# Two-layer graph attention, 64 graphs on one core: the loads of x and adj and the store of y move from SP's queue to ACT's

## The chip, the cores and the metric

The kernel runs on one core of a Trainium2 chip. The metric is the device time of one execution in microseconds (us), lower is better; the time given for a kernel is the median of its runs.

## What is computed

64 graphs of 256 nodes with 512 features pass through two layers. Both start from a layer norm with ReLU and add their result to their input.

```
h  = relu(layernorm(x));  Wh = h @ W
e  = leaky(Wh@a1 [i] + Wh@a2 [j]);  e = where(adj > 0, e, -9e15)
x1 = x + leaky(softmax(e, axis=1) @ Wh)

h  = relu(layernorm(x1));  q, k, v = h @ Wq + bq, h @ Wk + bk, h @ Wv + bv   # 8 heads of 64
p  = softmax(where(adj > 0, q @ k^T / 8, -1e9))
y  = x1 + relu((p @ v) @ Wo + bo)
```

x is (64, 256, 512) float32, adj is (64, 256, 256) int32, y has the shape of x. Every large product is taken as three float16 products (high part times high part, and the two cross products with the remainders), so most operands exist twice, as "hi" and "lo".

## The kernel before

Each engine runs its own hand-written loop, `body(i)` for i = 0 to 69, and semaphores order the engines against each other. In pass i an engine works on up to five graphs at once: the layer norm and the first projection of graph i-1 and i-2, the mixing of graph i-2, the second layer's norm and q/k products of graph i-3, its scores of graph i-4, and its output projection of graph i-5. All products but the scores go into four PSUM banks, `pj`, that are handed out in the fixed order `PJ_ORDER`; a product takes its bank when the one four places earlier has been evicted by DVE or ACT.

TensorE (PE) goes in each pass through: probabilities times v (`PV0`, `PV1`), the transposed scores terms (`ZT`), scores half 1, `WH0`, `V0`, `WH1`, `V1`, `Q0`, `K0`, `AT0` (first half of the mixing, from `p0_hi`/`p0_lo` and `wh_hi`/`wh_lo`), `WO0` (output projection, from `ot`), scores half 0, `WO1`, `AT1`, `Q1`, `K1`, `S`.

One chain of other engines' work matters for the texts below. x of graph g is loaded into `x_in` (two buffers). DVE takes its statistics (`stats_of(0, g, r)`, L765) and, after other work, the norm's terms (`norm_terms`, L776 and L777); POOL turns them into a factor (`norm_factors`, L327) and then works down its list without a branch: a probability remainder (L365), the mask from `adj_in` (`mask_of`, L335), `o_head` and `o_remainder` (L372, L376), `p0_head` (L351), another probability remainder, and `p0_remainder` (L355), which writes the `p0_lo` that `AT0` of PE reads. (The profile writes `p_lo` for `p0_lo`, since it leaves buffer numbers out.)

SP issues every DMA: five kinds of DMA transposes (`pt`, `h1t`, `ot`, `maskt`, `h0t`), the loads of x and adj, the store of y, and at the start the weights. Its queue is in order, and an issue that waits holds what is behind it. `load_x(g)` overwrites the buffer of graph g-2 and so waits until that graph has been normalised (`hn_done`) and added (`x1_done`, written by POOL's `residual`, L360). `load_adj(g)` waits for `mask_done`, `store_y(g)` for `y_done`.

Of the kernel before, what the change touches and what calls it, by code (L numbers as in the profile page):

```python
# [39 lines left out]
def need(eng, sem, value):  # L40

    if value > 0:
        eng.wait_ge(sem, value)


def build(nc, x, adj, w_gat, a_gat, wq, bq, wk, bk, wv, bv, wo, bo, out):
# [9 lines left out]
    def live(g):  # L56
        return 0 <= g < B

    with ExitStack() as ctx:
# [123 lines left out]
        x1_done = sem("x1_done")  # L183
# [33 lines left out]

        @block.sync
        def _(sp):
            def load_x(g):  # L220
                need(sp, hn_done[0], 2 * (g - 1))
                need(sp, x1_done, 2 * (g - 1))
                sp.dma_start(x_in[g % 2][:], x_rows[g]).then_inc(x_loaded[g % 2], 16)

            def load_adj(g):
                need(sp, mask_done, g)
                sp.dma_start(adj_in[:], adj_rows[g]).then_inc(adj_loaded, 16)

            def load_weight(m):
                sp.dma_start(w_raw[m], w_dram[m].rearrange("(c p) n -> p c n", p=P)).then_inc(w_loaded[m], 16)  # L230

            def transpose_h0(g):
                sp.wait_ge(h_lo_done[0], g + 1)
                need_product(sp, "WH1", g - 2)
                need_product(sp, "S", g - 2)
                sp.dma_start_transpose(h0t[g % 2][:].rearrange("p t r c q -> p (t r c) q"),
                                       h_parts[0][:].rearrange("p t n -> p (t n)")).then_inc(h0t_landed[g % 2], 16)

            def transpose_h1(g):
                sp.wait_ge(h_lo_done[1], g + 1)  # L240
                for step in H1_STEPS:
                    need_product(sp, step, g - 2)
                if g < 2:
                    sp.wait_ge(w_lo_done, 3)
                sp.dma_start_transpose(h1t[:, g % 2].rearrange("p t r c q -> p (t r c) q"),
                                       h_parts[1][:].rearrange("p t n -> p (t n)")).then_inc(h1t_landed[g % 2], 16)

            def transpose_mask(g):
                sp.wait_ge(mask_done, g + 1)
                if g:  # L250
                    need_evicted(sp, "ZT", g - 1)
                sp.dma_start_transpose(maskt[:].rearrange("p r t q -> p (r t) q"),
                                       mask[g % 4][:].rearrange("p r n -> p (r n)")).then_inc(maskt_landed, 16)

            def transpose_p(g, u):
                k = 4 * g + u
                sp.wait_ge(p_lo_done, k + 1)
                need_product(sp, "PV0", g - 1)
                need_product(sp, "PV1", g - 1)
                if g == 0:  # L260
                    sp.wait_ge(w_lo_done, 5)
                sp.dma_start_transpose(pt[:, u].rearrange("p t j k q -> p (t j k) q"),
                                       p_parts[k % 2][:].rearrange("p t n -> p (t n)")).then_inc(pt_landed[u], 16)

            def transpose_o(g):
                sp.wait_ge(o_lo_done, g + 1)
                need_product(sp, "WO0", g - 1)
                need_product(sp, "WO1", g - 1)
                sp.dma_start_transpose(ot[:].rearrange("p t r c q -> p (t r c) q"),
                                       o_parts[:].rearrange("p t n -> p (t n)")).then_inc(ot_landed, 16)  # L270

            def store_y(g):
                sp.wait_ge(y_done, 2 * (g + 1))
                sp.dma_start(out_rows[g], y_out[:]).then_inc(y_stored, 16)

            def load_attention():
                load_weight("gat")
                a_bcast = a_gat.rearrange("(s d) one -> one s d", s=2).to_broadcast([P, 2, D])
                sp.dma_start(a_rows[:], a_bcast).then_inc(a_loaded, 16)

            def load_biases():
                with nc.allow_non_contiguous_dma(reason="three bias vectors, once"):
                    for m, b in (("q", bq), ("k", bk), ("v", bv)):
                        sp.dma_start(bias_raw[m][:], b.rearrange("(c p) -> p c", p=P)).then_inc(bias_loaded, 16)
                sp.dma_start(bo_rows[:], bo.rearrange("(one d) -> one d", one=1).to_broadcast([P, D])).then_inc(bias_loaded, 16)

            def body(i):
                if live(i - 4):
                    transpose_p(i - 4, 0)
                if live(i - 3):  # L290
                    transpose_h1(i - 3)
                if live(i - 4):
                    transpose_p(i - 4, 1)
                if live(i - 5):
                    transpose_o(i - 5)
                if live(i - 1):
                    transpose_mask(i - 1)
                if live(i):
                    load_adj(i)
                if live(i - 4):  # L300
                    transpose_p(i - 4, 2)
                    transpose_p(i - 4, 3)
                if live(i - 1):
                    transpose_h0(i - 1)
                if live(i):
                    load_x(i)
                if i == 0:
                    load_attention()
                    load_weight("q")
                if i == 1:  # L310
                    load_weight("k")
                    load_weight("v")
                    load_weight("o")
                    load_biases()
                if live(i - 5):
                    store_y(i - 5)

            for i in range(B + PASSES_BEHIND):
                body(i)
            sp.wait_ge(y_stored, 16 * B)  # L320
# [260 lines left out]

        @block.scalar
        def _(act):
            def product(step, g):
                need_product(act, step, g)
                return pj[:, bank(step, g), :]
# [97 lines left out]
            def body(i):  # L684
                if live(i - 5):
                    p_head(i - 5, 3)
                if live(i - 4):
                    qk_head(i - 4, "q", 0)
                    qk_head(i - 4, "k", 0)
                if live(i - 3):  # L690
                    mix_leaky(i - 3, 0)
                if live(i - 4):
                    exps(i - 4, 0, 0)
                if live(i - 3):
                    mix_leaky(i - 3, 1)
                if live(i - 4):
                    exps(i - 4, 0, 1)
                    p_head(i - 4, 0)
                    qk_head(i - 4, "q", 1)
                    exps(i - 4, 1, 0)  # L700
                    qk_head(i - 4, "k", 1)
                if live(i - 3):
                    normalise(1, i - 3, 0)
                    normalise(1, i - 3, 1)
                if i == 3:
                    bv_head()
                if live(i - 4):
                    exps(i - 4, 1, 1)
                if live(i - 2):
                    z_leaky(i - 2)  # L710
                if live(i - 4):
                    p_head(i - 4, 1)
                if live(i - 2):
                    z_exp(i - 2)
                if live(i - 4):
                    exps(i - 4, 2, 0)
                if live(i - 2):
                    wh_head(i - 2, 0)
                if live(i - 4):
                    exps(i - 4, 2, 1)  # L720
                    v_head(i - 4, 0)
                    p_head(i - 4, 2)
                if live(i - 2):
                    p0_scaled(i - 2)
                if live(i - 4):
                    exps(i - 4, 3, 0)
                if live(i - 1):
                    normalise(0, i - 1, 0)
                if live(i - 4):
                    v_head(i - 4, 1)  # L730
                if live(i - 1):
                    normalise(0, i - 1, 1)
                if i == 1:
                    weight_head("gat")
                    wa_head()
                    weight_head("q")
                if i == 2:
                    weight_head("k")
                    weight_head("v")
                    weight_head("o")  # L740
                if live(i - 4):
                    exps(i - 4, 3, 1)
                if live(i - 2):
                    wh_head(i - 2, 1)
# [249 lines left out]
```

## Time and profile before

| | us |
|---|---|
| median of 3 runs | 2329.18 (2328.78 to 2331.96) |
| the profiled execution, own time | 2329.82 |
| its span in the profile | 2328.0 |
| PE busy | 2260.9 (97%) |
| POOL, ACT, DVE busy | 1646.5, 1568.6, 1290.7 |

The span runs from the first to the last instruction; 1.8 us of the execution's time lie outside it. An engine is busy when an instruction of it executes; waiting and DMA issuing by its sequencer don't count.

### The profile page before, as it was taken

To read this page: it belongs to the slowest core of one execution; us is meant where nothing else is said; L and a number is where in the kernel's file an instruction comes from. 1 tells how busy PE (TensorE), PEld (TensorE's weight loads), DVE (VectorE), ACT (ScalarE), POOL (GpSimd) and SP (SyncE) were. 2 spreads that over 40 slices of the span, in tenths; PEclk is the share of its full clock that TensorE was granted. 3 is DMA by queue.
4 is the path that set the end of the run, shared out by engine and by line. 5 is a ranking of instruction groups with operands and counts; after the bars stand their busy time and mean duration, and the time that the engine had idled before them with its cause. 6 is when DMAs were issued, how large, how long until landed. Compare 5 with 4: busy or idle time off the path is not lost.

```text
span 2328.0 us, 60540 instructions
## 1 busy us (share of the span) xinstructions
PE 2260.9 (97%) x21900; PEld 1481.6 (64%) x21900; DVE 1290.7 (55%) x5147; ACT 1568.6 (67%) x4040; POOL 1646.5 (71%) x1225
## 2 busy tenths in 40 slices
PE   2999999999999999999999999999999999999996
PEld 1666666666666666666666666666666666666664
DVE  4555655555556556556556456456556555555553
ACT  3767667667667677676676676676676676676662
POOL 4677777676776776776776776776777777777762
PEclk8999999999999999999999999999999999999998
DMA  5576786776667677677677767767767767767654
GB/s 167 113 152 137 153 152 137 150 151 144 146 148 149 140 155 145 139 153 148 141 151 153 141 147 152 146 145 150 149 137 154 153 136 154 154 136 149 147 112 107
DMA packets 1023688, 337.14 MB, mean 145 GB/s; under 512 B 971424, under 2 KB 987808, under 8 KB 1023392
## 3 DMA queue, kind: packets, MB, share of 16 engines
q1 hardware_dynamic: 1023392, 333.27, 69.0%
q8 instruction: 177, 2.90, 0.5%
q14 instruction: 119, 0.97, 0.1%
HBM read 56.37 MB, written 33.55 MB: 39 GB/s over the span
## 4 chain that ended last, share of the span: by engine, by line
PE 93%; POOL 2%; issue 1%; DVE 1%; DMA 1%; ACT 1%; SPq 0%; POOLq 0%; DVEq 0%; ACTq 0%
PE pj L427 28%; PE pj L428 28%; PE pj L429 28%; PE lg L513 8%; PE pj L468 1%; DMA x_in<-in_x_dram 1%; DMA ot<-o_parts 1%; PE pj L456 1%; POOL p_parts L365 1%; PE pj L458 0%; POOL o_parts L376 0%; POOL x L360 0%; DVE y_out L874 0%; POOL o_parts L372 0%; DVE stats L765 0%
## 5 line engine op out<-in xcount | busy, mean ns | idle before, releaser
L660 ACT ACTIVATE p_exp<-scores_neg,negmax 128x256 f32<-128x256 f32 x1024 | 507.8, 498 | 268.4 <-DVE negmax L829 265.1
L365 POOL TENSOR_TENSOR p_parts<-p_exp,p_parts 128x1024 f16<-128x1024 f32 x256 | 546.5, 2135 | 21.7 <-ACT p_parts L669 21.6
L360 POOL TENSOR_TENSOR x<-mixed,x_in 128x512 f32<-128x512 f32 x128 | 160.1, 1272 | 360.1 <-DVE y_out L858 347.5
L829 DVE CUSTOM_DVE_ANT_0 scores_neg<-lg,mask 128x256 f32<-128x256 f32 x1024 | 387.2, 420 | 0.4 <-issue 0.3
L756 DVE TENSOR_TENSOR wh_lo<-pj,wh_hi 128x512 f16<-128x512 f32 x128 | 87.8, 686 | 388.8 <-ACT wh_hi L602 388.8
L345 POOL TENSOR_TENSOR h_parts<-hn,h_parts 128x1024 f16<-128x1024 f32 x128 | 272.8, 2131 | 10.3
L427 PE MATMUL pj<-h1t,w_hi_q 128*128 128x256 f16 x1024 | 279.2, 273 | 0.9 <-DMA h1t<-h_parts 0.8
L429 PE MATMUL pj<-h1t,w_lo_q 128*128 128x256 f16 x1024 | 279.1, 273 | 0.0
L428 PE MATMUL pj<-h1t,w_hi_q 128*128 128x256 f16 x1024 | 279.1, 273 | 0.0
L427 PE MATMUL pj<-h1t,w_hi_k 128*128 128x256 f16 x1024 | 279.1, 273 | 0.0
L429 PE MATMUL pj<-h1t,w_lo_k 128*128 128x256 f16 x1024 | 279.1, 273 | 0.0
L428 PE MATMUL pj<-h1t,w_hi_k 128*128 128x256 f16 x1024 | 279.1, 273 | 0.0
L669 ACT ACTIVATE p_parts<-p_exp 128x1024 f16<-128x1024 f32 x256 | 269.4, 1052 | 4.9 <-DMA pt<-p_parts 2.8
L327 POOL TENSOR_TENSOR rstd<-var_eps,neg_half 128x2 f32<-128x2 f32 x128 | 92.1, 719 | 233.0 <-DVE var_eps L777 233.0
L853 DVE SCALAR_TENSOR_TENSOR y_out<-pj,out_bias 128x512 f32<-128x512 f32 x128 | 88.5, 692 | 272.1 <-PE pj L429 272.1
L427 PE MATMUL pj<-w_hi_o,ot 128*128 128x512 f16 x512 | 195.3, 381 | 11.6 <-DMA ot<-o_parts 11.6
L427 PE MATMUL pj<-w_hi_gat,h0t 128*128 128x512 f16 x512 | 196.4, 384 | 0.0
L428 PE MATMUL pj<-w_lo_gat,h0t 128*128 128x512 f16 x512 | 195.6, 382 | 0.3 <-issue 0.3
L429 PE MATMUL pj<-w_hi_gat,h0t 128*128 128x512 f16 x512 | 195.4, 382 | 0.0
L428 PE MATMUL pj<-w_lo_o,ot 128*128 128x512 f16 x512 | 194.6, 380 | 0.0
L429 PE MATMUL pj<-w_hi_o,ot 128*128 128x512 f16 x512 | 194.6, 380 | 0.0
L427 PE MATMUL pj<-w_hi_v,h1t 128*128 128x512 f16 x512 | 194.1, 379 | 0.0
(115 smaller groups left out, 6283.3 us busy)
## 6 DMA issues: line engine op xcount, KB each, us to landing
x_in<-in_x_dram SPq DMA_DIRECT2D x64, 512.0 KB, 4.2
out_dram<-y_out SPq DMA_DIRECT2D x64, 512.0 KB, 5.1
adj_in<-in_adj_dram SPq DMA_DIRECT2D x64, 256.0 KB, 3.3
pt<-p_parts SPq DMA_TRANSPOSE x256, 3.9
p_exp<-in_L_gnn_W_dram SPq DMA_DIRECT2D x1, 1024.0 KB, 7.5
scores_neg<-in_L_gnn_Wq_dram SPq DMA_DIRECT2D x1, 1024.0 KB, 10.4
maskt<-mask SPq DMA_TRANSPOSE x64, 2.5
h0t<-h_parts SPq DMA_TRANSPOSE x64, 4.4
```

The source lines that it names most:

```text
L327: pool.tensor_tensor(rstd[ln][:], var_eps[ln][:], neg_half[:], ALU.pow).then_inc(rstd_done[ln], 1)
L345: pool.tensor_tensor(h_parts[ln][:, 1, :], hn[ln][:].rearrange("p r d -> p (r d)"), h_parts[ln][:, 0, :], ALU.subtract).then_inc(h_lo_done ...
L360: pool.tensor_tensor(x1[g % 3][:, r, :], mixed[:, r, :], x_in[g % 2][:, r, :], ALU.add).then_inc(x1_done, 1)
L365: pool.tensor_tensor(p_parts[k % 2][:, 1, :], p_exp[:, k % 2, :, :].rearrange("p j n -> p (j n)"), p_parts[k % 2][:, 0, :], ALU.subtract). ...
L427: pe.matmul(dst, s_hi, m_hi, start=(i == 0), stop=False)
L428: pe.matmul(dst, s_hi, m_lo, start=False, stop=False)
L429: last = pe.matmul(dst, s_lo, m_hi, start=False, stop=(i == len(pairs) - 1))
L513: last = pe.matmul(lg[:, u % 2, j, r * N:(r + 1) * N], qq[h, u, r * P:(r + 1) * P], kk[h, u, :], start=(n == 0), stop=(n == 2))
L660: last = act.activation(p_exp[:, k % 2, s, :], scores_neg[:, k % 2, s, :], ACT.Exp, bias=negmax[:, k % 2, s:s + 1], scale=-1.0, accum_out= ...
L669: act.activation(p_parts[k % 2][:, 0, :], p_exp[:, k % 2, :, :].rearrange("p j n -> p (j n)"), ACT.Copy).then_inc(p_hi_done, 1)
L829: last = dve.tensor_tensor_reduce(out=scores_neg[:, k % 2, s, :], in0=lg[:, k % 2, j, r * N:(r + 1) * N], in1=mask[g % 4][:, r, :], scale= ...
L853: dve.scalar_tensor_tensor(out=y_out[:, r, :], in0=pj[:, bank(f"WO{r}", g), :], scalar=1 / WS ** 2, in1=out_bias[:], op0=ALU.mult, op1=ALU ...
```

## The change

Three functions move, unchanged, from SP's program into ACT's, and so onto ACT's own DMA queue. Their places in the pass change too: x of graph g is now asked for in ACT's pass g+1, after the fourth group of exponentials, instead of at the end of SP's pass g; y of graph g in pass g+6 instead of at the end of pass g+5; adj of graph g at the end of ACT's pass g, instead of in the middle of SP's.

```
         @block.sync
         def _(sp):
-            def load_x(g): ...
-            def load_adj(g): ...
-            def store_y(g): ...
@@ def body(i) of SP
                 if live(i - 1):
                     transpose_mask(i - 1)
-                if live(i):
-                    load_adj(i)
                 if live(i - 4):
                     transpose_p(i - 4, 2)
                     transpose_p(i - 4, 3)
                 if live(i - 1):
                     transpose_h0(i - 1)
-                if live(i):
-                    load_x(i)
...
-                if live(i - 5):
-                    store_y(i - 5)

         @block.scalar
         def _(act):
+            def load_x(g):
+                need(act, hn_done[0], 2 * (g - 1))
+                need(act, x1_done, 2 * (g - 1))
+                act.dma_start(x_in[g % 2][:], x_rows[g]).then_inc(x_loaded[g % 2], 16)
+
+            def load_adj(g):
+                need(act, mask_done, g)
+                act.dma_start(adj_in[:], adj_rows[g]).then_inc(adj_loaded, 16)
+
+            def store_y(g):
+                act.wait_ge(y_done, 2 * (g + 1))
+                act.dma_start(out_rows[g], y_out[:]).then_inc(y_stored, 16)
@@ def body(i) of ACT
                     exps(i - 4, 0, 1)
+                if live(i - 6):
+                    store_y(i - 6)
+                if live(i - 4):
                     p_head(i - 4, 0)
                     qk_head(i - 4, "q", 1)
                     exps(i - 4, 1, 0)
+                if live(i - 1):
+                    load_x(i - 1)
+                if live(i - 4):
                     qk_head(i - 4, "k", 1)
...
                 if live(i - 1):
                     normalise(0, i - 1, 1)
+                if live(i):
+                    load_adj(i)
                 if i == 1:
                     weight_head("gat")
```

SP's instructions of a full pass before, from the transposes of the last probabilities to `load_adj` (what each waits for stands in brackets):

```order
L262 DMA_TRANSPOSE pt<-p_parts 128x16x128 [waits pj_ready,p_lo_done] x2
L236 DMA_TRANSPOSE h0t<-h_parts 128x16x128 [waits pj_ready,h_lo_done0]
L223 DMA x_in<-in_x_dram 128x2x512 [waits x1_done,hn_done0]
L274 DMA out_dram<-y_out 128x2x512 [waits y_done]
L262 DMA_TRANSPOSE pt<-p_parts 128x16x128 [waits pj_ready,p_lo_done]
L245 DMA_TRANSPOSE h1t<-h_parts 128x16x128 [waits pj_ready,h_lo_done1]
L262 DMA_TRANSPOSE pt<-p_parts 128x16x128 [waits pj_ready,p_lo_done]
L269 DMA_TRANSPOSE ot<-o_parts 128x16x128 [waits pj_ready,o_lo_done]
L252 DMA_TRANSPOSE maskt<-mask 128x4x128 [waits pj_free0,mask_done]
L227 DMA adj_in<-in_adj_dram 128x2x256 [waits mask_done]
```

SP keeps the seven transposes in that order and has nothing else in a pass. ACT's instructions at the place where y and x now stand, in a full pass of the changed kernel:

```order
L624 ACTIVATE mixed<-pj 128x512 [waits x1_done,pj_ready]
L654 ACTIVATE p_exp,p_sum<-scores_neg,negmax 128x256 [waits p_inv_done,p_lo_done,masked_done]
L654 ACTIVATE p_exp,p_sum<-scores_neg,negmax 128x256
L576 DMA out_dram<-y_out 128x2x512 [waits y_done]
L663 ACTIVATE p_parts<-p_exp 128x1024 [waits pt_landed2,exp_done]
L636 ACTIVATE q_hi<-pj,bias_q 128x256 [waits pj_ready,lg_ready]
L636 ACTIVATE q_hi<-pj,bias_q 128x256
L654 ACTIVATE p_exp,p_sum<-scores_neg,negmax 128x256 [waits p_lo_done,masked_done]
L654 ACTIVATE p_exp,p_sum<-scores_neg,negmax 128x256
L568 DMA x_in<-in_x_dram 128x2x512 [waits x1_done,hn_done0]
L636 ACTIVATE k_hi<-pj,bias_k 128x256 [waits pj_ready,lg_ready]
```

Before, the same rows stood there without the two DMAs (L624, L654, L663 and L636 here are L630, L660, L669 and L642 of the profile before). At the start of the program ACT's rows now are:

```order
L572 DMA adj_in<-in_adj_dram 128x2x256
L568 DMA x_in<-in_x_dram 128x2x512
L591 ACT_TABLE_LOAD [waits x_loaded0]
L591 ACTIVATE hn<-x_in,shift,rstd 128x512 [waits shift_done0]
L591 ACTIVATE hn<-x_in,shift,rstd 128x512 [waits x_loaded0,shift_done0]
L572 DMA adj_in<-in_adj_dram 128x2x256 [waits mask_done]
L668 ACTIVATE w_hi_gat<-p_exp 128x2048 [waits w_loaded_gat]
L672 ACTIVATE wa_parts<-wa 128x4x2 [waits wa_summed]
```

The second load of adj, with its wait for the first mask, now stands ahead of the first weight's high part; SP's first issue is now the load of that weight.

## Rows read from the trace of the kernel before

**Rows 1.** The page: busy us and share of the span, by engine.

```profile
PE 2260.9 (97%) x21900; PEld 1481.6 (64%) x21900; DVE 1290.7 (55%) x5147; ACT 1568.6 (67%) x4040; POOL 1646.5 (71%) x1225
```

**Rows 2.** 140:2250: length, busy us of PE, PEld, DVE, ACT, POOL; clock, DMA share, GB/s.

```profile
140.00:2250.00 2110.00, 2106.21 (x20515) 1383.67 (x20513) 1186.46 (x4788) 1458.15 (x3778) 1532.52 (x1135) 1.00 0.71 146
```

**Rows 3.** One full pass on SP's queue: start us, us, what it issues.

```profile
1057.91 0.37 SPq L223 DMA_DIRECT2D x_in<-in_x_dram  x1
1058.34 0.46 SPq L274 DMA_DIRECT2D out_dram<-y_out  x1
...
1075.72 1.56 SPq L269 DMA_TRANSPOSE ot<-o_parts  x1
```

**Rows 4.** The same pass on POOL, DVE and PE: start, us, what, [idle before <-releaser].

```profile
1055.34 2.50 POOL L360 TENSOR_TENSOR x<-mixed,x_in 128x512 f32<-128x512 f32 x2 [5.32 <-DVE y_out L858]
1061.98 0.70 DVE L765 BATCH_NORM_STATS2 stats<-x_in 128x6 f32<-128x512 f32 x1 [0.41 <-DMA x_in<-in_x_dram]
1067.32 0.69 POOL L327 TENSOR_TENSOR rstd<-var_eps,neg_half 128x2 f32<-128x2 f32 x1 [1.78 <-DVE var_eps L777]
1078.29 1.17 POOL L355 TENSOR_TENSOR p_lo<-p,p_hi 128x512 f16<-128x512 f32 x1
1080.11 0.38 PE L427 MATMUL pj<-wh_hi,p_hi 128*128 128x512 f16 x1
1081.40 0.38 PE L427 MATMUL pj<-w_hi_o,ot 128*128 128x512 f16 x1
```

**Rows 5.** The pass before it, where x landed late: SP, DVE, POOL, PE.

```profile
1022.17 0.37 SPq L223 DMA_DIRECT2D x_in<-in_x_dram  x1
1027.53 0.69 DVE L765 BATCH_NORM_STATS2 stats<-x_in 128x6 f32<-128x512 f32 x1 [1.71 <-DMA x_in<-in_x_dram]
1043.59 1.16 POOL L355 TENSOR_TENSOR p_lo<-p,p_hi 128x512 f16<-128x512 f32 x1
1044.25 0.27 PE L429 MATMUL pj<-h1t,w_lo_k 128*128 128x256 f16 x1
1045.01 0.38 PE L427 MATMUL pj<-wh_hi,p_hi 128*128 128x512 f16 x1 [0.48 <-DVE q_lo L812]
```

**Rows 6.** DVE's waits for x, whole span: total us, times, longest us.

```profile
DVE stats L765 <- DMA x_in<-in_x_dram: 46.9, 59, 5.2
```

**Rows 7.** ACT in the pass of rows 4, around the new places.

```profile
1055.48 0.50 ACT L660 ACTIVATE p_exp<-scores_neg,negmax 128x256 f32<-128x256 f32 x1
1056.11 1.06 ACT L669 ACTIVATE p_parts<-p_exp 128x1024 f16<-128x1024 f32 x1
...
1058.58 0.49 ACT L660 ACTIVATE p_exp<-scores_neg,negmax 128x256 f32<-128x256 f32 x1
1058.98 0.19 ACT L660 ACTIVATION_READ_ACCUMULATOR p_exp<-scores_neg,negmax 128x1 f32 x1
1059.80 0.84 ACT L642 ACTIVATE k_hi<-pj,bias_k 128x256 f16<-128x256 f32 x2 [0.63 <-PE pj L429]
```

**Rows 8.** Wait instructions of ACT's sequencer in 1059:1061: count, ns, first and last start.

```profile
L595 ACTq EVENT_SEMAPHORE  x2: 38/38/38, 1059.9 to 1060.3; - x2
```

**Rows 9.** From issue to landing: x in 75:79, where no store follows it; adj, ot in 1075:1080.

```profile
x_in<-in_x_dram SPq DMA_DIRECT2D x1, 512.0 KB, 3.4
adj_in<-in_adj_dram SPq DMA_DIRECT2D x1, 256.0 KB, 3.3
ot<-o_parts SPq DMA_TRANSPOSE x1, 3.9
```

**Rows 10.** The start of the program: SP, DVE, POOL, ACT.

```profile
1.23 0.46 SPq L223 DMA_DIRECT2D x_in<-in_x_dram  x1
5.21 1.29 DVE L765 BATCH_NORM_STATS2 stats<-x_in 128x6 f32<-128x512 f32 x2 [5.21 <-DMA x_in<-in_x_dram]
8.19 1.93 POOL L335 TENSOR_SCALAR mask<-adj_in 128x512 bf16<-128x512 int32 x1
9.57 1.89 ACT L674 ACTIVATE w_hi_gat<-p_exp 128x2048 f16<-128x2048 f32 x1
```

More of the change, by code:

```diff
@@ L219, in _ @@
         def _(sp):
[L220 to L227, printed above, removed]
             def load_weight(m):
@@ L270, in transpose_o @@
                                        o_parts[:].rearrange("p t n -> p (t n)")).then_inc(ot_landed, 16)
-            def store_y(g):
-                sp.wait_ge(y_done, 2 * (g + 1))
-                sp.dma_start(out_rows[g], y_out[:]).then_inc(y_stored, 16)
             def load_attention():
```

## Prediction

> **What bounds the kernel now.** I read the page first: PE is busy 97% of the span, every other engine at most 71% [rows 1]. Then the stretches, to see where PE's idle time lies: from 140 to 2250 us PE is busy 2106.21 of 2110.00 us [rows 2]. So in the full passes only 3.8 us are idle, and the rest of its 67 us of idle time (2328.0 - 2260.9) is in the filling and the draining of the pipeline. A change that takes work from SP has nothing to win in the full passes but those 3.8 us. The question is what it can lose: how close behind PE the other engines run.
>
> For that I followed one pass from the load of x. SP issues it at 1057.91 [rows 3], 0.07 us after POOL's `residual` ends (1055.34 + 2.50 = 1057.84), which frees the buffer [rows 4]. DVE is idle for 0.41 us until x has landed, starts the statistics at 1061.98, POOL gets the norm's terms and starts `rstd` at 1067.32 and from there works without a pause down to `p_lo`, which ends at 1079.46; PE's `AT0` needs it and starts at 1080.11 with no idle time before it [rows 4]. One pass earlier x landed later: issued at 1022.17, DVE idle for 1.71 us, `p_lo` over at 1044.75, and `AT0` starts at 1045.01 after an idle time of PE [rows 5]. The profile puts that idle time down to `q_lo`; the start 0.26 us behind the end of `p_lo` says that it was `p_lo`, and 0.26 us is then the least distance between the two.
>
> This gives the slack. In the pass in time `AT0` began 0.65 us after `p_lo`, 0.39 more than that least distance. Its chain from the statistics to the end of `p_lo` took 17.48 us (1079.46 - 1061.98), in the late pass only 17.22 (1044.75 - 1027.53), so another 0.26 is absorbed on the way. x could have come 0.65 us later; **PE stands still for whatever DVE's wait for x exceeds 0.41 + 0.65 = 1.06 us**. Check: in the late pass 1.71 - 1.06 = 0.65. The row says 0.48 of idle time, but it counts from the end of a matmul row of 0.27 us (1044.25) [rows 5], and such rows overlap the next one in an unbroken run; the two agree within that overlap.
>
> How much of the 1.06 is used up already: DVE waits for x 59 times, 46.9 us in all, the longest 5.2 [rows 6]; the longest is the very first load (5.21 [rows 10]). The other 58 wait 0.72 us in the mean. The mean slack is 0.34 us a pass. That is the bound I work with: PE first, and 0.34 us behind it the chain x, DVE, POOL, `AT0`.
>
> **Part 1, x is issued later.** ACT reaches the new place after the fourth exponentials, whose last pieces start at 1058.58 and 1058.98 and end at 1059.17 [rows 7]. How early the DMA issues depends on ACT's sequencer. It does run ahead of its engine: it dealt with waits at 1059.9 and 1060.3 [rows 8] while `k_hi` (1059.80, 0.84 us) executed [rows 7]. Early end: the issue follows about 0.15 us behind the start of the last exponential, at 1058.7 to 1058.8, 0.8 us later than SP. Late end: it waits until the engine is empty, and the store of y ahead of it has done so too and cost its 0.46 us [rows 3]; then 1059.17 + 0.46 = 1059.6, 1.7 us later. I take 0.95, near the early end, because rows 8 show the sequencer ahead. Both waits of the load are over by then: the residuals end at 1057.84, and the normalising of the older graph was in the pass before.
>
> **Part 2, x travels alone.** Before, y was issued 0.43 us behind x [rows 3]; now it goes about 3 us ahead of it. Issue to DVE's start is 4.07 us in the pass in time (1061.98 - 1057.91); a load with no store behind it landed in 3.4 [rows 9]. So the relief lies between 0 and 0.7 us; I take 0.25, since the passes' transposes and other traffic stay.
>
> Together DVE's mean wait becomes 0.72 + 0.95 - 0.25 = 1.42 us, 0.36 above 1.06. Times 58 that is 21 us, of which some 4 us are in the time already [rows 2]: **+17 us**. Early end with full relief: 0.72 + 0.8 - 0.7 is less than before, 0 to -4 us. Late end without relief: 0.72 + 1.7 - 1.06 = 1.36, times 58, less 4: +75 us.
>
> **Part 3, ACT's own time.** Three issues a pass; two of them took SP 0.37 and 0.46 us [rows 3], and adj's I take like them. The store of y falls where ACT waits for its own exponentials anyway (`p_parts` starts at 1056.11), the load of x ahead of `k_hi`, where ACT is idle for 0.63 us waiting for PE [rows 7]. Without that cover they would delay `k_hi` by some 0.2 us. Nothing waits for y: POOL's residual at 1055.34 was itself released by y's result [rows 4], so `y_done` is there before ACT comes to the store. I cost this at nothing.
>
> **Part 4, adj.** It goes out at the end of ACT's normalising, which is close to where SP issues `ot` (1075.72); before, it followed 3 us behind. `ot` takes 3.9 us to land [rows 9], at 1079.6, and PE reads it at 1081.40 [rows 4]: 1.8 us of slack, of which 0.3 to 0.4 go to part 1. adj's 256 KB land in 3.3 us when issued behind transposes [rows 9]; x needs 3.4 for twice as much, so little of that is moving bytes, and I put the delay of `ot` under 1 us: nothing. Upper bound: all 3.3 us, 1.5 over what is left; that is a rival below.
>
> The Trainium skill (DMA: Bandwidth & Descriptors, "Queues, rings and completion order") says that each DMA engine takes turns between the queue rows, packet by packet, where one row alone is served in order. By that rule adj no longer stands behind `ot` but beside it. It speaks against the change and is the mechanism of that rival; no row here has two data queues at once, so the trace neither confirms nor denies it.
>
> **Part 5, the start.** The second load of adj now stands ahead of `w_hi_gat` on ACT and waits for the first mask, which ends at 10.12 (8.19 + 1.93), while `w_hi_gat` began at 9.57 [rows 10]: with the issue's 0.5 us it starts at 10.6 to 10.7, +1.1 us. x(0) used to go out at 1.23 ahead of the weights and was there at 5.21 [rows 10]; now 1 MB of weight travels beside it, which could cost up to 2 us more. Everything up to PE's first product hangs on that weight. Between +1 and +3 us I take **+2**. The end of the program issues its last store as soon as y is done, as before: 0.
>
> **Sum** against the profiled execution's 2329.82: + 17 + 2 = 2348.8. That execution lies 0.6 above the median of 2329.18, so 2348.2; I say 2349.
>
> **The rivals.**
> - *The new wait stays inside the slack.* The issue is at the early end and the relief large, so DVE's wait stays under 1.06 us in most passes. For it: rows 8. Against: the mean slack of 0.34 is less than half of the 0.8 us by which even an early issue is late. Steady part 0 to +3, start +1 to +2: 2330 to 2334.
> - *ACT issues DMAs only when its engine is empty, or more slowly than SP.* For it: no row has a DMA on ACT. Against: rows 8. x is then 1.4 to 1.7 us later: 0.72 + 1.4 - 0.25 - 1.06 = 0.81, times 58, less 4, is +43; the upper end +75. With the start 2374 to 2407.
> - *adj delays `ot`.* It decides from 1.5 us of delay on. At 3.3 us the loss would be 1.8 a pass, at 2 us 0.5: +30 to +100 us. Against it stands the small size of adj.
> - *Faster.* x travels without y, lands in 3.4 us, and the issue on ACT comes as early as 1058.3 (the sequencer two instructions ahead). From an issue less than about 0.35 us late with 0.7 of relief on, the 3.8 us of idle time vanish: 2326. Against: SP already issued x 0.07 us after the buffer was free, so an issue on ACT cannot be earlier, and the start costs 1 to 3 us.
>
> **How the numbers follow.** 0.2% of 2329 is 4.7 us, about what a measurement of this kernel can tell from no change. Forecast (+8 to +35 us, 2338 to 2365) 0.45; inside the slack 0.24; the late issue 0.20; `ot` 0.07; faster 0.04. Slower takes the first, third and fourth: 0.72; same 0.24; faster 0.04. The likeliest is 2349; its own range is 2338 to 2365. For 8 in 10 the range reaches down into the second case, to 2330, and up into the third, to 2392.
>
> **What would show it.** In the profile after, DVE's wait for x should be about 1.3 to 1.5 us in the mean instead of 0.72, the period of a full pass about 35.4 us instead of 35.10 (1080.11 - 1045.01), `AT0` should begin 0.26 us after `p_lo` in nearly every pass, and PE should be idle for about 20 us more between 140 us and the draining. ACT's issue of x should start 0.8 to 1.1 us behind the end of the residuals. Part 4 is wrong if PE is idle before the product of `ot`; part 5 if `w_hi_gat` starts before 10.6. The prediction is wrong if x is issued less than 0.5 us or more than 1.4 us later than before against the residuals, or if it lands in much less or more than 3.8 us.

## The result, and the profile after

| | before | after |
|---|---|---|
| median, us (5 runs each) | 2328.78 (2328.58 to 2331.96) | 2339.55 (2337.43 to 2343.45) |
| ratio to before | | 1.0047 [1.0034, 1.006] |
| profiled execution: own time, span | 2329.82, 2328.0 | 2338.4, 2336.6 |

The changed kernel is slower by 10.8 us in the medians and by 8.6 in the two profiled spans. The forecast of 2349 said slower and its range holds the time, but little more than half of the expected 20 us came, and they lie elsewhere than forecast.

First the page and the full passes of the changed kernel, against [rows 1, 2]: busy us and share by engine, then the DMA queues with packets, MB and share.

```profile
PE 2263.5 (97%) x21900; PEld 1481.2 (63%) x21900; DVE 1295.9 (55%) x5147; ACT 1566.7 (67%) x4040; POOL 1645.0 (70%) x1225
...
q1 hardware_dynamic: 971168, 249.37, 55.9%
q10 hardware_dynamic: 52224, 83.90, 11.0%
```

```profile
140.00:2250.00 2110.00, 2105.79 (x20512) 1383.30 (x20510) 1191.26 (x4791) 1454.97 (x3776) 1533.82 (x1137) 1.00 0.69 147
```

There are two queues with data now: the transposes and weights in q1, and 84 MB of x, adj and y in q10. PE is busy 2105.79 us of the 2110, before 2106.21. In this stretch PE lost 0.4 us, 0.9 by the table below: **the full passes lost under 1 us where I had forecast 17**. The loss must be in the filling or the draining.

Three times of PE cut the span. The first is the start of its first product. The second and third are `AT1`'s first product for the 4th and for the 62nd graph, which are 58 passes apart and bound what I call the steady part. For the changed kernel these are the following rows (before: 21.06, 138.22 and 2179.19).

```profile
25.90 0.16 PE L435 MATMUL pj<-wa_parts,h0t 128*128 128x4 f16 x1 [25.90 <-DVE wa_parts L881]
...
145.51 0.38 PE L408 MATMUL pj<-wh_hi,p_hi 128*128 128x512 f16 x1
...
2187.38 0.38 PE L408 MATMUL pj<-wh_hi,p_hi 128*128 128x512 f16 x1
```

The same was done for every run below. There is one profile for each kernel; the profiled executions of e1, e3, e4 and e6 were the slowest of their eleven, by 4.0, 1.4, 4.8 and 2.3 us over the medians that stand with the experiments. The full passes are the same program in after, e1 and e2, and their steady parts differ by 2.0 us: so far a single steady part can be trusted. "Steady" without any wait would be 58 x 35.10 = 2035.8 us (35.10 is the period of the prediction). The wait is DVE's mean wait for x over the 58 steady passes; landings are medians from issue to landing.

| profile | span | PE's first | start, to AT1 of 4th | steady | tail | wait for x | x lands | ot lands |
|---|---|---|---|---|---|---|---|---|
| before | 2328.0 | 21.06 | 138.22 | 2040.97 | 148.8 | 0.70 | 4.20 | 3.77 |
| after | 2336.6 | 25.90 | 145.51 | 2041.87 | 149.2 | 0.22 | 3.54 | 4.61 |
| e1 | 2335.5 | 21.49 | 142.77 | 2043.89 | 148.8 | 0.30 | 3.61 | 4.61 |
| e2 | 2332.9 | 21.14 | 141.19 | 2043.11 | 148.6 | 0.31 | 3.63 | 4.62 |
| e3 | 2328.0 | 21.11 | 142.28 | 2036.93 | 148.8 | 0.31 | 3.62 | 3.76 |
| e4 | 2335.7 | 21.08 | 141.49 | 2045.84 | 148.4 | 0.73 | 4.29 | 4.65 |
| e5 | 2325.5 | 21.23 | 140.90 | 2036.36 | 148.2 | 0.31 | 3.67 | 3.75 |
| e6 | 2328.6 | 21.14 | 141.31 | 2036.41 | 150.9 | 0.12 | 3.58 | 3.77 |
| e7 | 2338.7 | 20.98 | 138.73 | 2052.64 | 147.3 | 1.32 | 3.64 | 3.78 |
| e8 | 2404.3 | 21.26 | 142.25 | 2112.14 | 149.9 | 2.28 | 3.73 | 3.76 |
| e9 | 2325.5 | 20.82 | 140.77 | 2036.74 | 148.0 | 0.36 | 3.78 | 3.77 |
| e10 | 2321.4 | 21.07 | 136.96 | 2036.40 | 148.0 | 0.37 | 3.77 | 3.76 |
| e11 | 2326.9 | 21.43 | 137.27 | 2040.58 | 149.0 | 0.69 | 4.22 | 3.77 |

Of the 8.6 us of after, 7.3 are in the start (145.51 - 138.22), 0.9 steady and 0.4 in the tail.

**The start.** The changed kernel's ACT (its queue's issues are ACTq) and DVE, against [rows 10]:

```profile
1.25 0.53 ACTq L568 DMA_DIRECT2D x_in<-in_x_dram  x1
10.10 1.28 ACT L591 ACT_TABLE_LOAD   x1 [10.10 <-DMA x_in<-in_x_dram]
...
14.99 0.37 ACTq L572 DMA_DIRECT2D adj_in<-in_adj_dram  x1
15.41 1.91 ACT L668 ACTIVATE w_hi_gat<-p_exp 128x2048 f16<-128x2048 f32 x1 [0.91 <-POOL mask L316]
```

```profile
10.05 1.29 DVE L767 BATCH_NORM_STATS2 stats<-x_in 128x6 f32<-128x512 f32 x2 [10.05 <-DMA x_in<-in_x_dram]
...
17.35 3.06 DVE L865 SCALAR_TENSOR_TENSOR w_lo_gat<-p_exp,w_hi_gat 128x2048 f16<-128x2048 f32 x1 [5.47 <-ACT w_hi_gat L668]
```

The DMA issues of its first 10 us, with KB each and us from issue to landing:

```profile
p_exp<-in_L_gnn_W_dram SPq DMA_DIRECT2D x1, 1024.0 KB, 6.5
scores_neg<-in_L_gnn_Wq_dram SPq DMA_DIRECT2D x1, 1024.0 KB, 10.7
...
x_in<-in_x_dram ACTq DMA_DIRECT2D x1, 512.0 KB, 8.8
```

x(0) leaves at the same time as before (1.25 against 1.23) but lands after 8.8 us; before, DVE had it 4.0 us after the issue (5.21 - 1.23). The weights run beside it. The first weight, 1 MB, is there before x: issued at 0.72, it lands after 6.5 us. The queue as such is not slow, for in the full passes x lands in 3.5 us on it. With x 4.8 us late (10.05 - 5.21), the first high part begins at 15.41 instead of 9.57 and PE's first product at 25.90 instead of 21.06. One us of the 5.84 is given back on the way: the first weight's remainder on DVE takes 3.06 us, where it took 4.08 in the kernel before.

**The full passes.** One pass of the changed kernel on ACT, around y and x, against [rows 7]:

```profile
1063.31 0.39 ACTq L576 DMA_DIRECT2D out_dram<-y_out  x1
...
1066.15 0.51 ACT L654 ACTIVATE p_exp<-scores_neg,negmax 128x256 f32<-128x256 f32 x1
1066.22 0.37 ACTq L568 DMA_DIRECT2D x_in<-in_x_dram  x1
1066.57 0.19 ACT L654 ACTIVATION_READ_ACCUMULATOR p_exp<-scores_neg,negmax 128x1 f32 x1
1066.66 0.49 ACT L654 ACTIVATE p_exp<-scores_neg,negmax 128x256 f32<-128x256 f32 x1
1067.06 0.18 ACT L654 ACTIVATION_READ_ACCUMULATOR p_exp<-scores_neg,negmax 128x1 f32 x1
1067.88 0.84 ACT L636 ACTIVATE k_hi<-pj,bias_k 128x256 f16<-128x256 f32 x2 [0.64 <-PE pj L410]
```

The load of x stands behind two exponential instructions in the program (four pieces in the trace), yet is issued 0.07 us after the first piece has begun. ACT's sequencer had handed over both instructions. The same pass on POOL, DVE and PE, against [rows 4]:

```profile
1063.42 2.50 POOL L341 TENSOR_TENSOR x<-mixed,x_in 128x512 f32<-128x512 f32 x2 [5.72 <-DVE y_out L860]
```

```profile
1069.62 0.69 DVE L767 BATCH_NORM_STATS2 stats<-x_in 128x6 f32<-128x512 f32 x1
```

```profile
1088.19 0.38 PE L408 MATMUL pj<-wh_hi,p_hi 128*128 128x512 f16 x1
```

The residual ends at 1065.92 and x is issued 0.30 us later; SP did it in 0.07. So the issue is 0.2 us later, not 0.95; over the full passes the medians of the two kernels are 0.29 and 0.07 as well. DVE finds x landed: it starts the statistics with no idle time.

Waits of PE and of DVE over the changed kernel's span, against [rows 6]: total us, times, longest.

```profile
PE pj L435 <- DVE wa_parts L881: 25.9, 1, 25.9
PE pj L449 <- DVE s_terms L789: 16.3, 3, 12.6
PE pj L408 <- DMA ot<-o_parts: 15.5, 11, 8.0
PE pj L408 <- DVE wh_lo L758: 7.6, 1, 7.6
```

```profile
DVE stats L767 <- DMA x_in<-in_x_dram: 25.2, 26, 10.1
```

The kernel before answers with:

```profile
PE pj L454 <- DVE wa_parts L879: 21.1, 1, 21.1
PE pj L468 <- DVE s_terms L787: 14.3, 3, 10.7
PE pj L427 <- DMA ot<-o_parts: 11.6, 3, 7.9
PE pj L427 <- DVE wh_lo L756: 7.2, 1, 7.2
```

The wait for x went down, from 46.9 us to 25.2, 10.1 of them the first load. Only two of the waits in the full passes exceed 1.06 us, with 1.34 and 1.09. The first, second and fourth rows of PE are the start, and give 4.8 + 2.0 + 0.4 = 7.2 us, the 7.3 of the table. The third is the new wait: `ot` comes too late 11 times instead of 3. Both kernels have one of about 8 us in the tail, so 7.5 us stand against 3.7, and 8 of the waits, 3.8 us in all, lie in the steady part, where the kernel before has none. The issues of the whole span of the changed kernel say why:

```profile
adj_in<-in_adj_dram ACTq DMA_DIRECT2D x64, 256.0 KB, 3.0
...
ot<-o_parts SPq DMA_TRANSPOSE x64, 4.6
```

In the pass above, on ACT and on SP:

```profile
1083.37 0.38 ACTq L572 DMA_DIRECT2D adj_in<-in_adj_dram  x1
```

```profile
1083.80 2.46 SPq L260 DMA_TRANSPOSE ot<-o_parts  x1
```

`ot` needs 4.6 us in the median where it needed 3.8. The spread decides here: already before, PE reads `ot` 1.85 us after it has landed in the median, but in one steady pass `ot` took 5.34 us and was there only 0.05 us ahead of PE. With adj beside it the slowest steady pass took 7.36 us, and PE waited 1.56.

The theory at this point was: x and y on ACT gain about 4 us steady, adj beside `ot` costs as much, and the start costs the rest. The experiments separate these.

### The profile page after: what moved, and what is told of

Same layout as the page of the kernel before. It is cut to its first block, busy times and chain, and to the rows that moved or that the text cites. A ratio compares the mean times of both kernels' runs of the same rounds, so it can differ in the third digit from the quotient of the medians.

```text
span 2336.6 us, 60540 instructions
## 1 busy us (share of the span) xinstructions
PE 2263.5 (97%) x21900; PEld 1481.2 (63%) x21900; DVE 1295.9 (55%) x5147; ACT 1566.7 (67%) x4040; POOL 1645.0 (70%) x1225
## 4 chain that ended last, share of the span: by engine, by line
PE 88%; POOL 4%; DMA 3%; DVE 2%; issue 1%; ACT 1%; SPq 0%; POOLq 0%; ACTq 0%; DVEq 0%
PE pj L408 27%; PE pj L409 26%; PE pj L410 26%; PE lg L494 7%; DMA ot<-o_parts 3%; POOL p_parts L346 1%; POOL o_parts L357 1%; POOL mask L316 1%; PE pj L449 1%; PE pj L437 1%; POOL o_parts L353 0%; PE pj L439 0%; DMA x_in<-in_x_dram 0%; DVE stats L767 0%; POOL rstd L308 0%
## 5 line engine op out<-in xcount | busy, mean ns | idle before, releaser
L654 ACT ACTIVATE p_exp<-scores_neg,negmax 128x256 f32<-128x256 f32 x1024 | 507.7, 498 | 273.7 <-DVE negmax L831 270.5
L663 ACT ACTIVATE p_parts<-p_exp 128x1024 f16<-128x1024 f32 x256 | 269.2, 1052 | 4.6 <-DMA pt<-p_parts 2.5
```

Source lines behind the costliest of these rows:

```text
L654: last = act.activation(p_exp[:, k % 2, s, :], scores_neg[:, k % 2, s, :], ACT.Exp, bias=negmax[:, k % 2, s:s + 1], scale=-1.0, accum_out= ...
L663: act.activation(p_parts[k % 2][:, 0, :], p_exp[:, k % 2, :, :].rearrange("p j n -> p (j n)"), ACT.Copy).then_inc(p_hi_done, 1)
```

## The experiments

Diffs are against the changed kernel where nothing else is said; `load_x_sp` and `load_adj_sp` are the functions of before under another name. The ratios of the experiments are to the kernel before as it was measured with each of them, with medians of 2329.38 (e1 to e4), 2328.01 (e5 to e8) and 2329.56 (e9 to e11).

### e1 and e2: the start

e1 gives SP back x and adj of the first two graphs, at their places of before; e2 those of the first graph only (1 for 2).

```
+                if live(i) and i < 2:
+                    load_adj_sp(i)
...
+                if live(i) and i < 2:
+                    load_x_sp(i)
...
-                if live(i - 1):
+                if live(i - 1) and i - 1 >= 2:
                     load_x(i - 1)
...
-                if live(i):
+                if live(i) and i >= 2:
                     load_adj(i)
```

> The changed kernel, but x and adj of the first two graphs are loaded by SP at their old places; all later loads and all stores stay on ACT. Theory A (the loss is at the start: x(0) beside the weights, the wait for the first mask ahead of the first weight's high part, x(1) beside three weights): the first full pass is reached 7.3 us earlier, as before, and the steady part stays as in the changed kernel (2041.9 us against 2041.0), so the time is 1 us from before: 2329 to 2331. Theory B (the recorded prediction: x issued later in each pass is the loss, some 0.3 us a pass): only about 2 us come back, 2337 to 2338.

> Only x(0) and adj(0) are loaded by SP, ahead of the weights as before; x(1), adj(1) and all later ones stay on ACT. Theory A in its parts: x(0) landing at 10.0 instead of 5.2 us is worth 4.8 us at PE's first product, the rest (2.5 us) is the wait for the mask ahead of the weight's high part and x(1), which ACT issues behind its wait for the weight sums. So 4.8 us come back and about 2 to 2.5 us stay: 2333 to 2335, PE's first product at 21 to 22. If the whole loss is x(0), the time is that of the first experiment; if it is x(1) and the mask alone, it stays near 2339.

Measured (the range of the runs in round brackets, the 95% interval of the ratio in square ones): e1 2333.29 (2330.48 to 2337.28), ratio 1.0017 [1.0008, 1.0025]; e2 2334.62 (2331.49 to 2336.83), 1.0021 [1.0011, 1.003]. PE's first product is back at 21.5 and 21.1. From 1.0047 to 1.0017 is 0.30% or 7.0 us, and the first graph's two loads alone bring back 0.26%; the second graph's are not told apart from nothing. So most of the loss hangs on where the first graph's loads stand; of the two it is x(0), for the wait for it ended 4.84 us later (10.05 against 5.21) and PE's first product began 4.84 us later (25.90 against 21.06). What the wait for the mask and the early x(1) cost is not told apart from nothing, and e1 missed its expected 2329 to 2331 by 2 us.

But the tables of both profiles still show a start 3 to 4.5 us longer than before (142.77 and 141.19 against 138.22), with PE's first product in place. That is the subject of e9 to e11.

### e3, e4 and e6: which of the three DMAs

All keep the start on SP. e3 leaves adj on SP and has x and y on ACT; e4 has only adj on ACT; e6 only y.

```
+                if live(i):
+                    load_adj_sp(i)
...
-                if live(i):
-                    load_adj(i)
```

(This is e3, beside the edits of e1 for x; the other two go alike.)

> x(0) and x(1) on SP, every adj on SP in its old place, x from graph 2 on and every y on ACT. Theory A with its steady part (moving x and y wins the 3.8 us of PE's idle time because x lands 3.5 us after its issue instead of 4.2; moving adj costs about as much, because ot lands after 4.6 instead of 3.8 us and 9 passes stall for it): ot lands after 3.8 us again, PE's idle time in the full passes goes under 1.5 us, and the time is 3 to 4 us under before: 2325 to 2326. Rival (ot's longer time comes from x or y, or from ACT's queue as such, not from adj): ot still takes 4.6 us and the time is as in the first experiment, 2329 to 2331.

> The other half: only adj from graph 2 on goes on ACT's queue; x, y and the first two adj are SP's as before. Theory A: ot lands after about 4.6 us and some 9 passes stall for it (about 4 us), x lands after 4.2 us as before and its own late passes still stall (about 4 us): 2332 to 2334, slower than before. Rival (adj's place does nothing): 2329, as before.

> x and adj all on SP as before; only the store of y is on ACT, about 3 us ahead of x. If x landed sooner because y is not behind it (part 2 of the prediction), x lands after 3.5 to 3.6 us here too, DVE's wait for x falls from 0.7 to under 0.3 us and the steady part takes 2037 us. If it was ACT's queue that made x quick, x still takes 4.2 us and the steady part 2041.

Measured: e3 2328.65, 0.9995 [0.9987, 1.0004]; e4 2332.74, 1.0016 [1.0007, 1.0025]; e6 2328.35, 0.9997 [0.9989, 1.0006]. PE's waits for `ot` in e3 and in e4, and what `ot` and x need there:

```profile
ot<-o_parts SPq DMA_TRANSPOSE x64, 3.8
...
PE pj L421 <- DMA ot<-o_parts: 11.5, 3, 8.0
```

```profile
x_in<-in_x_dram SPq DMA_DIRECT2D x64, 512.0 KB, 4.3
...
ot<-o_parts SPq DMA_TRANSPOSE x64, 4.7
...
PE pj L427 <- DMA ot<-o_parts: 14.8, 11, 7.9
...
DVE stats L773 <- DMA x_in<-in_x_dram: 48.6, 59, 5.2
```

In e4 x is as before (48.6 us in 59 waits, against 46.9 in [rows 6]) and `ot` as after: the 11 waits come with adj. In e3 it is the other way round. Steady: e3 -4.0, e4 +4.9, sum +0.9, as in the changed kernel; with 2 us between equal programs, so close an agreement is in part chance. Of e4's +4.9 us the 8 waits for `ot` in the steady part are 3.7; the others of its idle stretches differ little from before. The median of e3 misses its expected 2325 to 2326 by more than 2 us, though the steady part gained what was expected. In its profile the start takes it back, and in the medians neither e3 nor e6 is told apart from before.

e6 shows what the gain of x is. x stays on SP, at its old place, and yet:

```profile
x_in<-in_x_dram SPq DMA_DIRECT2D x64, 512.0 KB, 3.6
```

```profile
DVE stats L767 <- DMA x_in<-in_x_dram: 11.8, 12, 5.3
```

It lands in 3.6 instead of 4.2 because y no longer leaves right behind it, and the steady part is 4.6 us shorter. Which engine issues x is not what helps. The tail of e6 is 2.1 us longer than that of before; I have no cause for it (an idle stretch of PE of 2.0 us that stands there is in the tail of before too), and the medians of e3 and e6 agree.

### e5: adj on ACT, but beside x

Is it the second queue as such that delays `ot`, or adj's place? e5 is e1 with adj issued right behind x.

```
                     load_x(i - 1)
+                    load_adj(i - 1)
...
-                if live(i):
-                    load_adj(i)
```

> As the first experiment (first two graphs' loads on SP, all else on ACT), but adj of graph g is issued on ACT right behind x of graph g, half a pass later than in the changed kernel and far from ot. Theory A (adj harms because its packets run beside those of ot): ot lands after 3.8 us again, PE is idle for 0.5 to 1.5 us in the full passes as with adj on SP, the steady part takes 2037 to 2038 us. Rival (ot is slower because SP and ACT both have a queue, wherever adj stands): ot stays at 4.6 us and the steady part at 2043 to 2044. If x is delayed by the adj behind it, DVE's wait rises from 0.3 us but stays under 1.06, so nothing.

Measured: 2326.94 (2324.31 to 2328.09), 0.999 [0.9981, 0.9999]. All three DMAs are on ACT's queue as in the changed kernel, and `ot` lands in 3.8 us again:

```profile
PE pj L421 <- DMA ot<-o_parts: 11.0, 2, 7.9
```

PE is busy 2109.88 of the 2110 us. The second queue as such costs nothing that this shows; adj costs when it leaves at the same time as `ot`.

### e7 and e8: does a late x cost what the prediction said?

The prediction's rule, "PE stands still for whatever DVE's wait for x exceeds 1.06 us", was not tested by the changed kernel, whose mean wait is 0.22 us. e7 is e3 with a wait that drains ACT ahead of the load; e8 is e3 with the load behind `k_hi`.

```
+                if live(i - 4):
+                    act.wait_ge(exp_done, 2 * (4 * (i - 4) + 1) + 1)
                 if live(i - 1) and i - 1 >= 2:
                     load_x(i - 1)
```

```
-                if live(i - 1) and i - 1 >= 2:
-                    load_x(i - 1)
                 if live(i - 4):
                     qk_head(i - 4, "k", 1)
+                if live(i - 1) and i - 1 >= 2:
+                    load_x(i - 1)
```

> Third experiment (x from graph 2 and y on ACT, adj on SP) with one wait more: ACT issues x only after its own exponentials just ahead have finished, the late end of the prediction's part 1. x is issued about 1.1 us later than without it. The rule of the prediction (PE stands still for what DVE's wait for x exceeds 1.06 us): DVE's wait 1.3 to 1.5 us in the mean, 0.3 to 0.4 us a pass, steady part 2037 + 17 to 23 = 2054 to 2060, time about 2346 to 2352. If the slack is larger than I worked out, the steady part stays under 2045.

> Third experiment with the load of x one place later on ACT, behind k_hi. The issue comes 1.9 to 2.2 us later than in the third experiment. Rule of 1.06 us: DVE's wait 2.1 to 2.6 us, PE idle for 1.0 to 1.5 us in each of 58 passes, steady part 2095 to 2125, time 2385 to 2415. If instead the chain absorbs more (PE stands still for only part of each us of delay), clearly less.

Measured: e7 2342.38 (2340.64 to 2344.05), 1.0061 [1.0046, 1.0077]; e8 2406.68 (2401.13 to 2407.65), 1.033 [1.0316, 1.0344]. In e7 x leaves 0.03 us after the end of the last piece of the exponentials (1064.88 + 0.19):

```profile
1064.88 0.19 ACT L663 ACTIVATION_READ_ACCUMULATOR p_exp<-scores_neg,negmax 128x1 f32 x1
1065.10 0.37 ACTq L581 DMA_DIRECT2D x_in<-in_x_dram  x1
```

The waits of DVE, in e7 and then in e8, and PE's first wait in e8:

```profile
DVE stats L776 <- DMA x_in<-in_x_dram: 84.4, 61, 5.1
```

```profile
DVE stats L774 <- DMA x_in<-in_x_dram: 141.8, 61, 5.4
...
PE pj L421 <- POOL p_lo L349: 63.5, 60, 2.6
```

The rule gives 1.32 - 1.06 = 0.26 us a pass for e7, and 2.28 - 1.06 = 1.22 for e8. The steady parts give (2052.64 - 2035.8)/58 = 0.29 and (2112.14 - 2035.8)/58 = 1.32. The rule holds within a tenth of a microsecond, and e8 is within its expected time, while e7's was put 4 us too high, at 2346 to 2352. In e8 PE's idle time bears the name of the chain's end, `p_lo`.

### e9, e10 and e11: the rest of the start

Between the first two graphs POOL takes a power of 2 numbers in each partition (`rstd`), while DVE works through three weight remainders. This is that place in e3, POOL and then DVE:

```profile
48.34 7.31 POOL L321 TENSOR_TENSOR rstd<-var_eps,neg_half 128x2 f32<-128x2 f32 x1 [1.35 <-DVE var_eps L786]
```

```profile
48.39 2.28 DVE L872 SCALAR_TENSOR_TENSOR w_lo_k<-h1t,w_hi_k 128x2048 f16<-128x2048 f32 x1
...
52.79 2.28 DVE L872 SCALAR_TENSOR_TENSOR w_lo_o<-pt,w_hi_o 128x2048 f16<-128x2048 f32 x1
```

The same instruction takes 0.69 us in a full pass [rows 4]. Here it takes 7.31 and ends 0.6 us after DVE's third remainder (55.65 against 52.79 + 2.28); in the profile of before it took 2.90 at this place. It is 7.31 in the profiles of e1, e3 to e6 and e8, 2.90 in before, e7, e10 and e11, and 0.71 in after, e2 and e9. The Trainium skill (SBUF — State Buffer, "SBUF: two separate sides") says that DVE and GpSimd share a port pair, that a DVE instruction with two inputs in SBUF takes it against a GpSimd instruction which reads SBUF, and that the holder keeps it for its whole instruction. These remainders have two such inputs, and the trace agrees as far as POOL ends behind DVE; that the 7.31 us span three of DVE's instructions, each a new one to start, is more than one instruction's hold, and no run here says why POOL did not get in between them.

e9 is e5 with DVE made to wait for POOL's power ahead of the remainders. e10 is e5 with two of the three remainders taken out of the way, to the end of the pass before; e11 is the same edit in the kernel of before.

```
                 if i == 3:
+                    dve.wait_ge(shift_done[1], 1)
                     scale_biases()
```

```
                     scale_biases()
-                    weight_remainder("k")
-                    weight_remainder("v")
                     weight_remainder("o")
...
                     wh_remainder(i - 2, 1)
+                if i == 2:
+                    weight_remainder("k")
+                    weight_remainder("v")
```

> Fifth experiment plus one wait: at the start of pass 3 DVE waits for POOL's rstd and shift of graph 0 before it makes the low parts of three weights. Theory C (between the first two graphs POOL's rstd, 0.7 us alone, takes 2.9 or 7.3 us because it runs beside DVE's 2.2 us instructions, and ACT, bv_lo and PE's second start wait for it): rstd takes 0.7 us in every run, the first full pass is reached 1.5 to 2.5 us earlier than in the fifth experiment (140.9), time 2324 to 2325.5, and the spread of the runs shrinks. If rstd is slow for another reason it still takes 7.3 us.

> Fifth experiment with two of the three weight remainders moved ahead, into the end of DVE's pass 2, where DVE is idle for 4.8 us before graph 0's second statistics. Theory C and the chain at the start: PE's second start (it waits for s_terms until 58) comes 2 to 5 us earlier, time 2322 to 2325: the version that should beat both kernels by 0.15 to 0.3%. If POOL's residuals of graph 0 are slowed by DVE's remainders now beside them, 0 to 1 us.

> The kernel before with the same move of two remainders and no DMA moved: what the start's repair brings by itself. 2 to 4 us: 2325 to 2327; the steady part stays at 2041 us.

Measured: e9 2328.59 (2327.26 to 2332.54), 1.0 [0.9991, 1.0009]; e10 2324.54 (2323.17 to 2327.05), 0.9978 [0.997, 0.9987]; e11 2327.35 (2325.34 to 2328.73), 0.9991 [0.9982, 1.0].

e10 and e11 came where they were expected, within 0.4 us; e9 missed its expected 2324 to 2325.5 by 3 us. The power did take 0.71 us, but then the remainders met POOL's longer instructions, POOL and DVE of e9:

```profile
47.61 0.71 POOL L321 TENSOR_TENSOR rstd<-var_eps,neg_half 128x2 f32<-128x2 f32 x1 [1.35 <-DVE var_eps L791]
...
52.11 4.04 POOL L339 TENSOR_TENSOR h_parts<-hn,h_parts 128x1024 f16<-128x1024 f32 x1
```

```profile
51.05 3.12 DVE L877 SCALAR_TENSOR_TENSOR w_lo_v<-pt,w_hi_v 128x2048 f16<-128x2048 f32 x1
54.10 4.20 DVE L877 SCALAR_TENSOR_TENSOR w_lo_o<-pt,w_hi_o 128x2048 f16<-128x2048 f32 x1
```

`h_parts` takes 4.04 us here instead of 2.12 to 2.13, and the last remainder 4.20 instead of 2.28. The 4.04 is also in the profiles of after and e2, the other two in which the power took 0.71. An order for one pair of instructions moves the contention to the next; the start stays at 140.77.

From PE's first product to `AT1` of the 4th graph the profiles fall into groups by this place. It takes 117.2 and 117.8 us where the power took 2.90 (before, e7), 119.6 to 120.1 where it took 0.71 and `h_parts` 4.04 (after, e2, e9), 119.7 to 121.3 where it took 7.31, and 115.8 and 115.9 with the remainders moved (e11, e10).

In e10 only one remainder is left there, and the start is 136.96, the shortest of all. e10 is the fastest kernel of the study: 0.22% or 5.0 us under before in the medians; in the profiles its steady part is 4.2 us shorter than that of e11 (2036.40 against 2040.58), which differs from it in the queues alone. The interval reaches to 0.9987, so it is faster, but whether by more than 0.2% isn't settled.

## Why the prediction was right and wrong

**The bound and the slack: right.** The full passes are PE's, and a late x costs what the rule says (e7, e8).

**Part 1, x issued 0.95 us later: this is the step that failed.** "ACT reaches the new place after the fourth exponentials" took the place in the program for the time of the issue. I had rows 8, in which the sequencer deals with waits while its engine works, and still let it run ahead by one instruction only. It ran ahead by two instructions, four pieces in the trace, and the issue came 0.2 us later than SP's: less than the 0.5 us that the prediction itself named as a sign of being wrong. For x and y the rival "Faster", to which I gave 0.04, had the mechanism: two instructions ahead, an issue less than 0.35 us late, full relief, and the 3.8 us of idle time gone, as in the full passes of e3. As a forecast of the time it was wrong all the same, because of adj and the start. e7, which forces the late issue of part 1, loses 0.6%; that is what the prediction described and the changed kernel does not do.

**Part 2, relief of 0.25 us: mis-sized.** It is 0.66 (4.20 - 3.54), near the upper bound of 0.7 that the load without a store gave [rows 9]. e6 shows that the absence of the store is its cause. With both corrected, the wait is 0.70 + 0.2 - 0.66 = 0.24 us, measured 0.22, and where I had +17 us the profile of e3 has -4.0.

**Part 3, ACT's time: right.** `k_hi` still waits for PE for 0.64 us behind the two issues, and e3, with two of the three issues on ACT, loses nothing in the steady part.

**Part 4, adj at nothing: wrong.** `ot` lands 0.8 us later (3.77 to 4.61), inside the bound of 1 us, but the slack of 1.8 us that I read in one pass is about the median and not what every pass has: in 8 steady passes PE now waits, 3.8 us in all, and e4's steady part grows by 4.9. The price is far under the rival's +30 to +100, and the mechanism is the rival's. The Trainium skill (DMA: Bandwidth & Descriptors, "Queues, rings and completion order") has each DMA engine take turns between the queue rows, packet by packet. e3, e4 and e5 agree with it in its effect: adj costs when it leaves beside `ot`, and nothing when it leaves beside x, on the same queue.

**Part 5, the start at +2: mis-sized.** It is +7.3. I let x(0) be late by up to 2 us beside the weight; it was 4.8. The Trainium skill (DMA: Bandwidth & Descriptors, "Issuing engines are not separate DMA queues") says that DMAs of several issuing engines run on the same 16 and interleave. What I missed is what follows from it at the start: SP's queue had put x(0) first, and with two queues nothing does, so 512 KB had to share with the 2.5 MB that SP issues for the weights and the attention vector by 1.77. In the DMA view x needed 8.8 us and the first weight 6.5. The wait of `w_hi_gat` for the mask, of which I expected 1.1 us, is in the row at 15.41 with 0.91. Another 2.5 us of the start (7.3 - 4.8) lie behind PE's first product. There after belongs to the profiles with `h_parts` at 4.04 us and before to those with the power at 2.90, which by the stretches given above is a difference of 2 to 3 us. The prediction had no term for this contention, and with one profile for each kernel it isn't shown that the change of queues brings it about.

**The sum.** In the medians (by ratios of 2329) the +10.8 us are +7.0 for the start (after to e1), +5.1 for adj (e1 to e3, 1.0017 to 0.9995) and -1.2 for x and y (e3 to before), which is not told apart from nothing: the interval of e3 runs from 0.9987 to 1.0004. In the profiles x and y give -4.0 steady, and e3's longer start (142.28) eats that. That the time fell inside the range was luck: a loss of 17 us stood where none was, and two that were too small elsewhere.

## What to carry to other kernels

In this kernel one queue also served as a priority (x(0) landed after 4.0 us ahead of the weights, after 8.8 beside them). So before a load is moved to a second queue, look at what it stood ahead of, above all in the first microseconds, and at what will now leave at the same moment as a transfer with little slack. The place of a DMA in a compute engine's program was not its time here; it may leave as soon as the instructions ahead of it are handed over, so read its issue against its engine in a trace, or place a wait if it must not. The gain in the full passes needed one DMA only: the store of y out from behind the load of x. And read a slack from the slowest passes, not from a typical one.

## What the runs showed of the hardware

- ACT's sequencer issues a DMA 0.07 us after the start of the first of four queued pieces (1066.22 against 1066.15), 1.0 us before the last of them ends (1067.24); a wait for their result moves it to the end (e7). In the full passes an issue takes ACT 0.37 to 0.39 us; before, the medians on SP were 0.37 for x, 0.46 for y and 0.57 for adj.
- A POOL instruction on 2 numbers a partition took 0.7, 2.9 or 7.3 us beside DVE's remainders of 2.3 us each. All three values occur among kernels with the same programs on POOL and DVE (before, after, e3). That small differences of arrival decide which, and that this also makes the spread between runs of one kernel (3 to 7 us), is argued, not shown.
- A 128x1024 subtraction on POOL took 4.04 us instead of 2.12 beside such a remainder, which itself then took 3.12 or 4.20 instead of 2.28 (after, e2, e9).
- `ot`, a transpose of the same size each time, landed after 3.7 to 5.4 us in the steady passes of before, and after up to 7.4 with a 256 KB load issued 0.4 us ahead of it on the other queue.
